# Two batch halves run half a stage apart through attention and expert stages

## The chip, the core and the metric

The kernel runs on one core of a Trainium2 chip. The core has five engines with their own instruction queues: TensorE (PE: matmuls, and PEld for its weight loads), VectorE (DVE), ScalarE (ACT), GpSimd (POOL) and SyncE (SP). Each runs its queue in order; between engines there are semaphores only. The metric is the device time of one execution, in microseconds (us), here as the median of three runs. The granted clock of TensorE is given as a share of 2.4 GHz, so that 0.5 is 1.2 GHz.

## What is computed

The input x is (2, 512, 128): two batch halves of 512 tokens, each with its own 77 context rows. Eight stages are added to it in a row, each on a layer norm of what stands there:

```python
x = x + attn0(norm(x), ctx)        # 16 heads of 8, softmax over 77 keys
x = x + moe0(norm(x))              # 8 experts, top 2, gelu
x = x + attn1(norm(x), ctx)
x = x + moe1(norm(x))              # 16 experts, top 1, and a shared expert
x = x + gaussian_attn(ctx, norm(x))  # softmax * exp(-(j - p)^2 / 128), tanh([c, h] @ Wc.T)
x = x + moe2(norm(x))              # 7 experts, top 2, and a shared expert
x = x + attn3(norm(x), ctx)
x = x + local_transformer(x)       # two layers of windowed attention and a gated feed forward
```

Nothing in the first seven stages mixes the two halves; each half could go through them by itself. Within a half, routing needs all of its 512 tokens before any expert runs.

## The kernel before, in words

x lies in SBUF as 8 tiles of 128 tokens (NT = 8), half b being tiles 4b to 4b + 3 (HT = 4). The stages stand in `order`: att 0, moe 0, att 1, moe 1, l2x (the Gaussian-weighted attention), moe 2, att 2, then the local layers. Each engine's program is a function per kind of stage, called in this order, so the order of the work is written out by hand.

**Attention.** TensorE makes keys and values of both halves (`keys_values`, lines 550 to 561), ScalarE copies the values out of PSUM and GpSimd multiplies them with a head mask into `v_bd`. It makes queries of each half (L583), with a low part that VectorE adds. Then tile by tile: scores (L594), on VectorE the maximum (L1735) and the subtraction (L1738), the exponential on ScalarE (L1149), the turn of the probabilities (L607), their copy (L1155), and the products with the values (L618); `normalise` (L1745) divides. `project` (L635 and L638) is the output projection of a half, `add` puts it on x. Then come the statistics and the norm of the next stage (GpSimd takes the power -0.5 that gives rstd).

**Expert stage.** Logits come from the router, VectorE picks the top experts (`rank`), TensorE counts with triangular matrices (`ranks`, L695 to L699), and VectorE gives each token a row (`place`, ending at L1868). GpSimd scatters the normed tokens to DRAM, 128 rows per indirect DMA (L1491), eight for a half with top 2. They are padded per expert to blocks of 128 rows: 15, 19 and 14 blocks a half in the three stages (NB), in groups of four. SyncE loads the groups (`load_group`), the weights of each block (`fetch`, a ring of 9, 9 and 8) and stores the outputs (`store_group`). `stream(m, b)` is the loop over the blocks of a half: turn a group (L734), hidden product (L752 or L761), activation, output product (L778), and the copy to `ysb` (L1973). GpSimd gathers the outputs back (L1503) and VectorE adds them to x (`combine`, L1937 and L1945). Stages 1 and 2 also have a shared expert on all tokens (hidden product L713, output product L723), ahead of the streams.

**The order of the halves.** Both streams of a stage run one behind the other. The combine of half 0 is threaded into the stream of half 1, at step 8, 6 or 8 (`late_step`). The combine of half 1 follows it, and only then, from line 531 on, keys and values, turns and queries of the next attention. The Gaussian-weighted attention (L841 to L869 on TensorE, L2050 the add of its tanh) treats both halves between the second and the third expert stage.

## Time and profile before

| what | value |
|---|---|
| median of 3 runs | 868.17 us (867.56 to 868.77) |
| the profiled execution | 867.98 us |
| its span, first to last instruction | 866.2 us |
| mean granted TensorE clock | 0.884 |
| TensorE busy | 642.4 us, 74% |
| VectorE busy | 461.5 us, 53% |
| ScalarE busy | 365.1 us, 42% |
| GpSimd busy | 259.8 us, 30% |
| DMA | 74.02 MB, mean 85 GB/s |

In the profile a row of a timeline is: start, duration in us, engine, line, operation, output<-inputs, shapes, number of instructions in a row, and in brackets how long the engine had been idle and what ended that. A busy share is an average over the whole span. The stages differ: the table by stretches below shows TensorE's busy time between the marks that divide the stages. The local layers take the span from about 570 us on, with code that the change leaves alone.

### The profile page before, as it was taken

The page shows a single profiled execution, that of the slowest core. Times are in us where ns is not written, and L with a number is a line of the kernel's source. Part 1 is how long each engine was busy: PE and PEld are TensorE (multiplying, and loading weights), DVE is VectorE, ACT ScalarE, POOL GpSimd, SP SyncE. Part 2 cuts the span into 40 slices and gives each one's busy share as a digit, 9 for nine tenths or more (in the row PEclk, how much of TensorE's full clock was granted, in tenths as well). Part 3 has the DMA queues.
Part 4 walks back from the last instruction along what each step waited for, and adds up shares of the span by engine and source line. Part 5 has one row for each costly group of instructions (what it writes and reads, how often), then busy time and mean ns, then how long its engine had stood idle before and what let it go on. Part 6 is the DMA issues. An engine that isn't in the chain of part 4 may idle for free.

```text
span 866.2 us, 12292 instructions
## 1 busy us (share of the span) xinstructions
PE 642.4 (74%) x4229; PEld 550.3 (64%) x4229; DVE 461.5 (53%) x1187; ACT 365.1 (42%) x765; POOL 259.8 (30%) x228
## 2 busy tenths in 40 slices
PE   5887189737898777368699827987897758777875
PEld 4586189735785466245699716965776547656764
DVE  6784601317866433346333367668876746467432
ACT  2552066413743132022322125636776626645632
POOL 5100600336001201204303171237665066036200
PEclk9898589887998998768899878989999979999987
DMA  5040759520000568303598310111010000010000
GB/s 220 1 116 1 263 167 348 187 79 3 1 1 5 152 173 229 95 1 125 202 321 288 104 31 0 56 52 29 19 25 7 13 13 19 1 25 18 1 14 13
DMA packets 52904, 74.02 MB, mean 85 GB/s; under 512 B 4892, under 2 KB 40298, under 8 KB 52586
## 3 DMA queue, kind: packets, MB, share of 16 engines
q1 hardware_dynamic: 50282, 67.97, 25.0%
q0 software_dynamic: 2560, 5.25, 1.9%
q8 instruction: 35, 0.57, 0.3%
q14 instruction: 27, 0.22, 0.1%
HBM read 57.61 MB, written 11.93 MB: 80 GB/s over the span
## 4 chain that ended last, share of the span: by engine, by line
PE 43%; DVE 20%; issue 11%; ACT 9%; POOL 9%; DMA 7%; SPq 2%; DVEq 0%; POOLq 0%; ACTq 0%
PE ps L618 5%; PE ps L778 4%; PE ps L761 3%; POOL yg L1503 3%; PE ps L607 2%; PE ps L713 2%; PE ps L752 2%; POOL rn L1528 2%; DMA y_rows<-ysb 2%; DMA yg<-y_rows,pos 2%; DVE e_sb L1738 2%; DVE mx L1735 2%; PE ps L561 2%; PE ps L723 2%; PE ps L955 2%
## 5 line engine op out<-in xcount | busy, mean ns | idle before, releaser
L1443 POOL TENSOR_TENSOR rstd<-ve,mhalf 128x4 f32<-128x4 f32 x20 | 20.6, 1029 | 260.6 <-DVE ve L1586 260.6
L1503 POOL DMA_INDIRECT yg<-y_rows,pos x40 | 38.4, 959 | 169.4 <-issue 127.9
L778 PE MATMUL ps<-wring,prod 128*128 128x128 f32 (+1 forms) x484 | 70.9, 287 | 12.8 <-DVE ysb L1973 8.3
L778 PEld LDWEIGHTS ps<-wring,prod 128*128 128x128 f32 (+1 forms) x484 | 63.4, 201 | 14.7 <-issue 7.8
L618 PE MATMUL ps<-v_bd,pT 128*128 128x144 f32 x480 | 64.1, 290 | 1.6 <-ACT pT L1155 1.6
L1528 POOL TENSOR_TENSOR rn<-ssq,mhalf 128x16 f32<-128x16 f32 x16 | 46.5, 2906 | 60.9 <-DVE ssq L2093 60.1
L618 PEld LDWEIGHTS ps<-v_bd,pT 128*128 128x128 f32 x480 | 61.4, 193 | 2.3 <-ACT pT L1155 2.3
L1973 DVE COPY ysb<-ps 128x128 f32<-128x128 f32 x96 | 26.0, 286 | 64.4 <-PE ps L778 60.0
L1965 DVE TENSOR_TENSOR prod<-gate,ps 128x384 f32<-128x384 f32 (+2 forms) x48 | 23.7, 493 | 66.1 <-ACT gate L1260 63.6
L1260 ACT ACTIVATE gate<-ps 128x384 f32<-128x384 f32 (+2 forms) x48 | 21.2, 442 | 69.7 <-PE ps L761 42.5
L1155 ACT ACTIVATE pT<-ps 128x512 f32<-128x512 f32 (+1 forms) x72 | 35.2, 520 | 28.6 <-PE ps L607 28.3
L607 PE MATMUL ps<-cst,e_sb 128*128 128x128 f32 x240 | 36.8, 287 | 10.4 <-ACT e_sb L1149 7.6
L1253 ACT ACTIVATE prod<-ps,b1s 128x128 f32<-128x128 f32 x120 | 33.9, 372 | 24.5 <-PE ps L752 24.5
L761 PE MATMUL ps<-xsT,wring 128*128 128x128 f32 x336 | 44.2, 285 | 0.0
L761 PEld LDWEIGHTS ps<-xsT,wring 128*128 128x128 f32 x336 | 42.2, 202 | 0.0
L1735 DVE TENSOR_REDUCE mx<-ps 128x16 f32<-128x1232 f32 x24 | 34.6, 1441 | 12.1 <-PE ps L594 12.0
L2111 DVE TENSOR_REDUCE sum<-ps 128x4 f32<-128x512 f32 x32 | 22.0, 688 | 33.5 <-ACT ps L1340 33.1
L1149 ACT ACTIVATE e_sb<-e_sb 128x1232 f32<-128x1232 f32 x24 | 29.5, 1231 | 23.3 <-DVE e_sb L1738 23.2
L909 PE MATMUL ps<-cst,qk 128*128 128x128 f32 x128 | 21.4, 293 | 23.9 <-POOL qk L1539 21.5
L535 PE MATMUL ps<-w_hi,x_hi 128*128 128x512 f32 x48 | 24.5, 511 | 19.1 <-DVE r L2083 5.8
L1340 ACT ACTIVATE ps<-ps,nb 128x128 f32<-128x128 f32 x128 | 35.6, 343 | 6.8 <-DVE nb L2105 6.4
L1491 POOL DMA_INDIRECT xs_rows<-xn,pos x32 | 31.1, 973 | 22.6 <-DVE pos L1868 13.7
(282 smaller groups left out, 1699.9 us busy)
## 6 DMA issues: line engine op xcount, KB each, us to landing
wring<-in_w SPq DMA_DIRECT2D x29, 544.0 KB, 5.8
wring<-in_w SPq DMA_DIRECT2D x30, 512.0 KB, 5.9
wring<-in_w SPq DMA_DIRECT2D x38, 192.0 KB, 2.9
xsl<-xs_rows SPq DMA_DIRECT2D x20, 256.0 KB, 4.9
y_rows<-ysb SPq DMA_DIRECT2D x20, 256.0 KB, 4.1
v_mix<-v_all SPq DMA_DIRECT2D x28, 128.0 KB, 2.2
xs_rows<-xsl SPq DMA_DIRECT2D x8, 256.0 KB, 3.5
w_raw<-in_w SPq DMA_DIRECT2D x2, 768.0 KB, 4.7
```

What stands on the lines that cost most here:

```text
L607: last = pe.transpose(bank[4 + n % 2][:, (c % 4) * P:(c % 4 + 1) * P], e_sb[:, t % 2, c * P:(c + 1) * P], ident)
L618: last = pe.matmul(bank[7][:, 0:VW], pT[:, t % 2, c * P:(c + 1) * P], v_bd[:, (t // HT) * NC + c, :, :].rearrange("p h d -> p (h d)"), sta ...
L761: last = pe.matmul(bank[hid_bank(m, n) + up][:, c * P:(c + 1) * P], w[:, c0:c0 + P], xb, start=True, stop=True)
L778: last = pe.matmul(y_of(nb_), a, w[0:r, c0 + c * P:c0 + (c + 1) * P], start=(c == 0), stop=(c == CH[m] - 1))
L1149: act.activation(e_sb[:, t % 2, 0:H * L], e_sb[:, t % 2, 0:H * L], ACT.Exp).then_inc(s["exp_done"], 1)
L1155: act.activation(pT[:, t % 2, 4 * k * P:4 * k * P + w], bank[4 + n % 2][:, 0:w], ACT.Copy)\
L1253: last = act.activation(acts[:, n % 3, c * P:(c + 1) * P], bank[hid_bank(m, n)][:, c * P:(c + 1) * P], ACT.Gelu, bias=b1s[:, b, j, c:c + 1])
L1340: last = act.activation(e, e, ACT.Exp, bias=nb3[:, u % 2, k:k + 1])
L1491: pool.indirect_dma_start(xs_rows[b][:, :], bass.IndirectOffsetOnAxis(pos[:, b, k * HT + t:k * HT + t + 1], 0), src, None).then_inc(s_sc[b ...
L1503: pool.indirect_dma_start(yg[:, k, t, :], None, y_rows[b][0:NB[m] * P, :], bass.IndirectOffsetOnAxis(pos[:, b, k * HT + t:k * HT + t + 1], ...
L1528: pool.tensor_tensor(rn[:, n % 2, :], ssq[:, n % 2, :], mhalf[:, 0:2 * LH], ALU.pow).then_inc(s["pool_rn"], 1)
L1735: then(dve.tensor_reduce(m, sp_, AX.X, ALU.max))
```

## The change

Attention 0 still treats both halves. From there on half 1 runs half a stage behind half 0:

- The tail of attentions 0 and 1 also does the router, ranks and places of half 0 of the following expert stage; those of half 1 stand in the first steps of stream (m, 0).
- The shared expert of half 1 stands between the two streams of stages 1 and 2.
- Attentions 1 and 2 start with the queries of half 0 right behind the last stream. On VectorE combine and statistics of half 1 stand behind tile 2. On TensorE the turn, the queries and the first scores of half 1 stand behind the turn of tile 3 (`late_half`). Both halves use the same four PSUM banks for queries.
- `project(0)` stands ahead of the turn of tile 6.
- Keys and values are made one stage earlier, and VectorE masks the values straight from PSUM (`values_placed`), in place of a ScalarE copy and GpSimd products. GpSimd's memset of the ones in `qs` is done once for all and once more in stage 2, for the part that other tiles overlie.
- The Gaussian-weighted attention of half 0 follows stream (1, 1). That of half 1 has its scores ahead of stream (2, 0) and the rest in its steps 0 to 3.
- SyncE issues weight fetches block by block, and the group loads behind the stores. Loads of half 1 wait until the second last group of half 0.
- A norm stands between the two rounds of a scatter (`between`), and `combine(2, 0)` moves to step 3.

Core of the diff, the SyncE program, the helpers for semaphore counts and TensorE first:

```diff
...
+            if (j, b) in ((L2_HEAD, 1), (MOE_HEAD[2], 0)):
+                return 2 * L2_HEAD + 3 if b else 2 * L2_HEAD + 2
             return 2 * j + b + 1
 
+        def added(stage, b):
+
+            if (stage, b) in ((("moe", 1), 1), (("l2x", 0), 0)):
+                return before[("l2x", 0)] + (1 if b else 0)
+            return before[stage] + b + 1
...
+                    for j in groups[m][q]:
+                        n = NB[m] * b + j
+                        while fetched < min(B * NB[m], n + 1 + RING[m]) and (fetched < NB[m] or n >= NB[m] - 5):
+                            fetch(m, fetched)
+                            fetched += 1
                     store_group(m, b, q)
+                    while loaded < min(len(both), k + 4) and (loaded < nq or k >= nq - 2):
+                        load_group(m, *both[loaded])
+                        loaded += 1
...
+                else:
+                    m = i - 1 if i == 1 else 2
+                    pe.wait_ge(s["e_taken"], block_base[m, 1] + NB[m])
 
                 def queries(b):
 
                     pe.wait_ge(s["xhi_ready"], half_at(j, b))
-                    if b == 1:
+                    if b == 1 and i == 0:
                         pe.wait_ge(s["brow_ready"], i + 1)
+                    if b == 1 and i > 0:
+                        pe.wait_ge(s["sub_done"], NT * i + HT)
                     for g in range(G):
-                        pe.matmul(bank[4 * b + g][0:96, :], aw[:, i, 96 * g:96 * g + 96], half(acc, b), start=True, stop=True)\
+                        pe.matmul(bank[(4 * b if i == 0 else 0) + g][0:96, :], aw[:, i, 96 * g:96 * g + 96], half(acc, b), start=True, stop=True)\
...
+                if i == 0:
+                    queries(1)
                 for t in range(NT):
-                    if t + 1 < NT:
+                    late_half = i > 0 and t == HT - 1
+                    if t + 1 < NT and not late_half:
                         scores(t + 1)
+                    if t == 6:
+                        project(0)
                     turn(t, (0, 1))
+                    if t == 7 and i in ahead:
+                        turn_x(ahead[i], ahead[i], 0)
                     if t > 0:
                         values(t - 1)
-                    turn(t, (2,))
                     if t == 5:
                         turn_out(0)
-                    if t == 6:
-                        project(0)
+                    turn(t, (2,))
+                    if late_half:
+                        turn_x(j, j, 1)
+                        queries(1)
+                        scores(t + 1)
...
-                if i in ahead:
-                    pe.wait_ge(s["x_added"], before[("att", i)] + 1)
-                    turn_x(ahead[i], ahead[i], 0)
                 if i == 2:
                     turn_stream(0)
+                else:
+                    router(i, 0)
                 turn_out(1)
+                if i < 2:
+                    ranks(i, 0)
                 project(1)
...
+                    stream(1, 0, {1: lambda: ranks(1, 1), 3: l2_map})
+                    shared_hidden(1, 1, range(SHARED[1]))
+                    shared_out(1, 1)
+                    pe.wait_ge(s["sh_added"], 2)
+                    stream(1, 1, {2: lambda: turn_x(L2_HEAD, L2_HEAD, 0)})
+                    l2_scores(0)
+                    l2_turn(0)
+                    l2_context(0)
+                    l2_out(0)
...
+                    pe.wait_ge(s["e_taken"], block_base[2, 0])
+                    turn_x(MOE_HEAD[2], MOE_HEAD[2], 0)
+                    router(2, 0)
+                    shared_hidden(2, 0, range(2))
+                    ranks(2, 0)
+                    shared_hidden(2, 0, range(2, SHARED[2]))
+                    shared_out(2, 0)
+                    pe.wait_ge(s["sh_added"], 3)
+                    keys_values(2)
+                    turn_x(L2_HEAD, L2_HEAD, 1)
+                    l2_scores(1)
+                    pe.wait_ge(s["v_ready"], 3 * VG)
+                    pe.wait_ge(s["brow_ready"], 3)
+                    stream(2, 0, {0: lambda: l2_turn(1), 1: lambda: l2_context(1), 2: lambda: l2_out(1),
+                                  6: lambda: second_head(2), 7: lambda: router(2, 1), 9: lambda: ranks(2, 1)})
+                    shared_hidden(2, 1, range(SHARED[2]))
+                    shared_out(2, 1)
+                    pe.wait_ge(s["sh_added"], 4)
+                    stream(2, 1, {7: lambda: turn_x(ATT_HEAD[2], ATT_HEAD[2], 0)})
...
```

GpSimd and VectorE:

```diff
...
+                    if k == 1 and between:
+                        norm(*between)
...
+                scatter(m, 0, ((MOE_HEAD[0], (1,)), None, (L2_HEAD, (1,)))[m])
+                if m > 0:
+                    norm(MOE_HEAD[m], (1,))
+                scatter(m, 1)
                 if m == 2:
-                    norm(MOE_HEAD[m], (0,))
-                norm(MOE_HEAD[m], (1,))
-                scatter(m, 0)
-                scatter(m, 1)
+                    pool.wait_ge(s["sh_added"], 4)
+                    pool.memset(qs[96:P, 0:2, :].bitcast(F32), 1.0).then_inc(s["pool_set"], 1)
+                    pool.wait_ge(s["pool_set"], 4)
                 gather(m, 0)
                 norm(after_moe[m], (0,))
+                if m == 1:
+                    norm(MOE_HEAD[2], (0,))
                 gather(m, 1)
+                if m != 1:
+                    norm(after_moe[m], (1,))
...
+
+                for vg in range(VG):
+                    dve.wait_ge(s["v_ps"], VG * i + vg + 1)
+                    src = bank[V_BANK[vg]].rearrange("p (c h d) -> p c h d", c=4, h=H)
+                    m = cst[:, C_VM + 4 * vg * H:C_VM + 4 * (vg + 1) * H].rearrange("p (c h) -> p c h", c=4)
+                    dve.tensor_tensor(v_bd[:, 4 * vg:4 * vg + 4, :, 0:DK], src,
+                                      m.unsqueeze(3).to_broadcast([P, 4, H, DK]), ALU.mult).then_inc(s["v_ready"], 1)
...
+                    if i > 0 and t == HT - 1:
+                        normal(jh, 1)
+                    if t == 7 and i in ahead:
+                        normal(ahead[i], 0)
                     if t >= 2:
                         normalise(t - 2)
+                    if i > 0 and t == 2:
+                        if i == 2:
+                            weigh(2, 1)
+                        combine(2 * (i - 1), 1)
+                        statistics(1, added(("moe", 2 * (i - 1)), 1))
+                        variance(1, 6)
+                    if i > 0 and t == HT - 1:
+                        query_low(1)
                     if i == 0 and t == 2:
                         tables()
                     if i == 0 and t == 3:
                         window()
-                    if t == 7:
+                    if t == 6:
                         add(0)
-                        if i in ahead or i == 2:
-                            dve.wait_ge(s["x_added"], before[("att", i)] + 1)
-                            statistics(0)
-                            variance(0, 6)
+                        statistics(0, added(("att", i), 0))
+                        variance(0, 6)
...
+                else:
+                    rank(i, 0)
+                    if i == 1:
+                        weigh(1, 0)
+                        scale(0)
+                    place(i, 0)
...
+                    stream(1, 0, {1: lambda: place(1, 1), 4: l2_map})
+                    shared(1, 1, range(SHARED[1]))
+                    add_shared(1, 1)
+                    combine(1, 0)
+                    next_norm(1)
+                    stream(1, 1, {1: lambda: normal(L2_HEAD, 0)})
+                    l2_mask(0)
+                    l2_weights(0)
+                    l2_add(0)
...
+                    normal(MOE_HEAD[2], 0)
+                    rank(2, 0)
+                    shared(2, 0, range(2))
+                    place(2, 0)
+                    shared(2, 0, range(2, SHARED[2]))
+                    add_shared(2, 0)
+                    combine(1, 1)
+                    statistics(1, added(("moe", 1), 1))
+                    variance(1, 6)
+                    keys_full(2)
+                    values_placed(2)
+                    normal(L2_HEAD, 1)
+                    l2_mask(1)
+                    keys_split()
+                    l2_weights(1)
+                    weigh(2, 0)
+                    stream(2, 0, {3: lambda: l2_add(1), 5: lambda: normal(MOE_HEAD[2], 1), 8: lambda: rank(2, 1),
+                                  9: lambda: place(2, 1), 11: lambda: keys_stacked(range(2)),
+                                  12: lambda: keys_stacked(range(2, HG))})
+                    shared(2, 1, range(SHARED[2]))
+                    add_shared(2, 1)
+                    stream(2, 1, {3: lambda: combine(2, 0), 4: lambda: next_norm(2), 5: lambda: normal(ATT_HEAD[2], 0)})
...
```

The next rows show how the instructions stand. On TensorE, at the passage from the first expert stage to the second attention, before (L778 is the output product of a block, L550 and L561 are keys and values, L542 is a turn of x, L583 are queries, L594 scores):

```order
L778 MATMUL ps<-wring,prod 128x128 x12
L550 MATMUL ps<-ctxT,aw 96x154 x4
L554 MATMUL ps<-aw,vec 1x128
L561 MATMUL ps<-aw,ctx_rep 128x128 x12
L542 MATMUL ps<-cst,xn 128x128 x4
L561 MATMUL ps<-aw,ctx_rep 128x128 x8
L583 MATMUL ps<-acc,aw 96x512 x4
L542 MATMUL ps<-cst,xn 128x128 x4
L594 MATMUL ps<-k_st,qs 128x308 x4
```

and after (L822 is the output product of a block, L611 are queries, L624 scores, L637 turns of probabilities):

```order
L822 MATMUL ps<-wring,prod 128x128 x12
L611 MATMUL ps<-acc,aw 96x512 x4
L624 MATMUL ps<-k_st,qs 128x308 x8
L637 MATMUL ps<-cst,e_sb 128x128 x10
L624 MATMUL ps<-k_st,qs 128x308 x4
L637 MATMUL ps<-cst,e_sb 128x128 x8
L648 MATMUL ps<-v_bd,pT 128x144 x10
```

Keys, values and the turn of x have left the place between the last block and the queries.

On VectorE, at tiles 2 and 3 of the second attention, before (L1735 is the maximum, L1738 the subtraction, L1745 and L1746 normalise a tile):

```order
L1735 TENSOR_REDUCE mx<-ps 128x16
L1738 TENSOR_TENSOR e_sb<-ps,mx 128x1232
L1745 RECIPROCAL rsum<-ps 128x16
L1746 TENSOR_TENSOR on<-ps,rsum 128x128
L1735 TENSOR_REDUCE mx<-ps 128x16
L1738 TENSOR_TENSOR e_sb<-ps,mx 128x1232
```

and after (L1815, L1818, L1825 and L1826 are the same four, L2042 is the combine of half 1, L1651 to L1658 its statistics, L1664 its norm):

```order
L1818 TENSOR_TENSOR e_sb<-ps,mx 128x1232
L1825 RECIPROCAL rsum<-ps 128x16
L1826 TENSOR_TENSOR on<-ps,rsum 128x128
L2042 SCALAR_TENSOR_TENSOR x<-yg,g_k,x 128x128 x8
L1651 BN_STATS stats<-x 128x6 x4
L1656 BN_AGGR mv<-stats 128x2 x4
L1658 TENSOR_SCALAR ve<-mv 128x4
L1815 TENSOR_REDUCE mx<-ps 128x16
L1818 TENSOR_TENSOR e_sb<-ps,mx 128x1232
L1664 TENSOR_SCALAR xn<-x,mv,rstd 128x128 x4
L1825 RECIPROCAL rsum<-ps 128x16
L1826 TENSOR_TENSOR on<-ps,rsum 128x128
```

Seventeen instructions on half 1 (L2042 to L1658) now stand between tile 2 and the maximum of tile 3, and four (L1664) behind the subtraction of tile 3, ahead of the next division.

On TensorE, at the passage between the two streams of the third expert stage, before (L761 is the hidden product, L778 the output product, L734 the turn of a group):

```order
L761 MATMUL ps<-xsT,wring 128x128 x6
L778 MATMUL ps<-wring,prod 128x128 x3
L761 MATMUL ps<-xsT,wring 128x128 x6
L778 MATMUL ps<-wring,prod 128x128 x6
L734 MATMUL ps<-cst,xsl 128x128 x4
L761 MATMUL ps<-xsT,wring 128x128 x12
```

and after (L805, L822 are the same products, L755 and L767 hidden and output product of the shared expert):

```order
L822 MATMUL ps<-wring,prod 128x128 x3
L805 MATMUL ps<-xsT,wring 128x128 x6
L822 MATMUL ps<-wring,prod 128x128 x6
L755 MATMUL ps<-acc,wring 128x512 x4
L755 MATMUL ps<-acc,wring 96x512 x2
L767 MATMUL ps<-wring,sha 128x128 x12
L778 MATMUL ps<-cst,xsl 128x128 x8
L805 MATMUL ps<-xsT,wring 128x128 x12
```

The shared expert of half 1 now stands between the last block of half 0 and the turn of the next group.

## Rows read from the trace of the kernel before

**Rows 1.** The page, part 4: the chain that ended last, by engine.

```profile
PE 43%; DVE 20%; issue 11%; ACT 9%; POOL 9%; DMA 7%; SPq 2%; DVEq 0%; POOLq 0%; ACTq 0%
```

**Rows 2.** TensorE by stretches: us, length, busy (instructions), clock, DMA share, GB/s.

```profile
182.00:209.00 27.00, 9.64 (x54) 0.68 0.21 56
209.00:261.00 52.00, 46.21 (x316) 1.00 0.00 1
302.00:353.00 51.00, 37.70 (x265) 0.93 0.68 192
353.00:391.00 38.00, 16.09 (x71) 0.64 0.10 27
491.00:570.00 79.00, 56.66 (x372) 0.87 0.14 45
713.00:717.00 4.00, 3.97 (x20) 0.63 0.00 0
```

**Rows 3.** Timeline of VectorE, 180 to 200 us: start, us, instruction, [idle before it, releaser].

```profile
181.91 0.29 DVE L1973 COPY ysb<-ps 128x128 f32<-128x128 f32 x1 [0.60 <-PE ps L778]
...
196.45 1.53 DVE L1945 SCALAR_TENSOR_TENSOR x<-yg,g_k,x 128x128 f32<-128x128 f32 x5 [2.17 <-DMA yg<-y_rows,pos]
```

**Rows 4.** Timeline of TensorE, 198 to 229 us.

```profile
198.08 2.34 PE L550 MATMUL ps<-ctxT,aw 128*96 128x154 f32 x8 [16.21 <-issue]
...
209.09 1.10 PE L583 MATMUL ps<-acc,aw 128*96 128x512 f32 x2 [0.69 <-ACT ytmp L1130]
...
214.32 0.83 PE L594 MATMUL ps<-k_st,qs 128*128 128x308 f32 x4 [1.12 <-DVE qs L1725]
...
222.00 1.06 PE L607 MATMUL ps<-cst,e_sb 128*128 128x128 f32 x8 [2.84 <-ACT e_sb L1149]
...
226.08 2.62 PE L618 MATMUL ps<-v_bd,pT 128*128 128x144 f32 x20
```

**Rows 5.** Timeline of VectorE at 386 us.

```profile
386.26 0.69 DVE L2050 TENSOR_TENSOR x<-x,th 128x512 f32<-128x512 f32 x1 [9.49 <-ACT th L1309]
```

**Rows 6.** Chain of waits, 60 to 120 us: start, us, what.

```profile
66.03 0.41 PE ps L635 x2
...
76.17 0.27 DVE rsum L1745
...
90.59 1.32 POOL xs_rows L1491
```

**Rows 7.** Groups by line: busy us, mean ns | idle before, releaser.

```profile
L1738 DVE TENSOR_TENSOR e_sb<-ps,mx 128x1232 f32<-128x1232 f32 x24 | 34.6, 1441 | 0.8
...
L1735 DVE TENSOR_REDUCE mx<-ps 128x16 f32<-128x1232 f32 x24 | 34.6, 1441 | 12.1 <-PE ps L594 12.0
...
L1149 ACT ACTIVATE e_sb<-e_sb 128x1232 f32<-128x1232 f32 x24 | 29.5, 1231 | 23.3 <-DVE e_sb L1738 23.2
```

**Rows 8.** Timeline of TensorE at six places.

```profile
286.26 3.68 PE L713 MATMUL ps<-acc,wring 128*128 128x512 f32 x8
...
301.55 0.66 PE L734 MATMUL ps<-cst,xsl 128*128 128x128 f32 x4 [0.78 <-DVE x L1925]
...
377.03 2.08 PE L869 MATMUL ps<-alT,ctx_n 77*128 77x512 f32 x2 [0.68 <-ACT alT L1304]
...
413.90 2.94 PE L723 MATMUL ps<-wring,sha 128*128 128x128 f32 x24 [1.93 <-DVE sha L1920]
...
454.79 0.60 PE L734 MATMUL ps<-cst,xsl 128*128 128x128 f32 x4
...
713.03 1.12 PE L909 MATMUL ps<-cst,qk 128*128 128x128 f32 x4 [3.99 <-POOL qk L1539]
```

**Rows 9.** Scatter of token rows, L1491: DMA from issue to landing.

```profile
DMA to landing us min/median/max: 2.5/4.3/5.7
```

**Rows 10.** Timeline of GpSimd at 461 us.

```profile
461.78 0.98 POOL L1503 DMA_INDIRECT yg<-y_rows,pos  x1 [40.53 <-issue]
```

**Rows 11.** Gather of expert outputs, L1503: all its instructions, ns min/median/max.

```profile
L1503 POOL DMA_INDIRECT yg<-y_rows,pos x40: 940/955/1003, 152.3 to 503.2; - x40
```

596 lines of the change are left out of this document (284 added, 312 removed).

## The prediction

> **What bounds the kernel now.** I read the chain of waits first: of the chain that ended last only 43% is TensorE, 20% VectorE, and 27% (issue, GpSimd, DMA) is waiting for routing traffic [rows 1]. Then the table by stretches of TensorE: from 182 to 570 us every second stretch is a join between two stages in which TensorE is poorly filled. 182 to 209 has 9.6 us of work in 27, 353 to 391 has 16.1 in 38, 491 to 570 has 56.7 in 79 [rows 2]. Within a join the timeline of VectorE and TensorE shows why: the first expert stage's last block is copied at 182.2, the second half's combine waits for its gathered rows until 196.5, TensorE resumes at 198.1, and the queries start at 209.1 [rows 3, 4]. The half that was finished long before waits with it. The change starts the finished half at once, so I price it join by join, each stretch from its first event before to the same event after. Everything behind 570 us is unchanged code; I move it as a block.
>
> The profiled execution took 867.98 us (span 866.2), the median of the timed runs is 868.17: the difference is 0.02%, so the sum is made against 867.98 and stands for the median too.
>
> **The start and the first expert stage: about +1 us.** The value tiles are now masked by VectorE straight from PSUM, five operations of 128x512; a VectorE operation on such a tile from PSUM takes 0.69 us (the add at 386.26 [rows 5]), so 3.5 us stand ahead of the normalisation and the key tiles, of which I take 3.1 as exposed in the first attention; the ScalarE copies (0.60 each, two of them on the path) and all of GpSimd's masks go. Its bounds are +1.4 (key work hidden) and +3.5. In its tail, project(0) moves from behind tile 6's turn to ahead of it. A projection is 8 pieces of 0.41 = 3.3 us [rows 6], VectorE waits for it, adds and takes statistics (2.2 us), and only then takes the last tile's maximum (1.44) and subtraction (1.44), with the exponential 1.23 behind [rows 7]. TensorE had 0.87 + 2.45 + 0.2 us of other work there before it; so the last values end 3.4 us later. Against this, half 0's router no longer stands behind them. Before, 14.4 us lie between the end of the last values (76.2, where VectorE takes them up) and the first scatter (90.6) [rows 6], of which project(1), its add, statistics and normal took 8; now the last values end at 76.2 + 3.1 + 3.4 = 82.7, and normalise, rank, counts, place and issue follow, 6.6: 89.3, that is -1.3. A norm among the eight transfers of the scatter adds 1.05, and the ranks and the turn inside the first expert stream 1.1. Sum +0.8.
>
> **First join (182.2 to 209.1): -26.5.** Queries of half 0 need only the last copied block and tables already made in the stream. So 26.9 us become 0.4 [rows 3, 4].
>
> **Second attention (209.1 to 260.8, 51.7 us): +19.3.** Four terms. (a) The fill: before, first values start 17.0 us after the queries [rows 4]; with the second half's queries and their 2.7 us of low parts gone it is 15.0: -2.0. (b) At tile 2 VectorE now does combine(.,1) and statistics, 2.8 + 1.5 = 4.3 us, in a period of 4.3 us of which it uses 2 x 1.44 [rows 7] + 0.55: +4.1 with nothing else to cover it. The gathered rows are there: before they landed 14.3 us after the stream's last copy [rows 3], and VectorE gets to tile 2's end at 18.5. (c) The break between tiles 3 and 4: turn_x 0.66, ScalarE's copy 0.6, then from queries to scores 5.2 us [rows 4], scores 0.83, maximum and subtraction 2.9, exponential 1.23, turn 0.87: 12.6 us from one turn to the next values where 1.7 stood, +10.9. Nothing lies beside it, since values(3) is queued behind turn(4). (d) The tail as above with the turn and normal of the next stage: +3.4. Sum +16.3. The breaks also leave TensorE idle for 4.7 us (ahead of turn(3)) and 4.2 us (ahead of turn(4)). After a gap of 3.99 us [rows 8] the stretch 713 to 717 shows a clock of 0.63 [rows 2], between the lower level (1.2 GHz, 0.5) and the upper (2.4 GHz, 1): 0.37 of 4 us lost, so two such gaps cost 1.5 us each: +3.0. The Trainium skill (TensorE: Matmul & The Clock Gate, Part 1) says that "the default state is throttled, and activity releases the throttle", and the row agrees. By it the three joins that close would give back a cold start each; they lie inside the stretches that are replaced whole, so the sum by the rule is the same less at most 1.5 us for each.
>
> **Second expert stage.** 260.8 to the first turned group at 301.55 [rows 8], 40.8 us: only half 0 is routed and only its shared expert stands ahead. Router 1.0, rank 1.9, weigh and scale 1.4, place 2.2, first scatter 0.3 later, its last transfer starts 3.8 after that and lands 6.9 later (an estimate; landing alone has a median of 4.3 and a maximum of 5.7 [rows 9]), the load of the group 4.3: 21.8, so -19.0. TensorE's own 18 us fit beside it. The stream, 302 to 353 with 37.7 us busy in 51 [rows 2], is split: half 0 takes 19 blocks at 0.8 + 2.0 to turn the groups + 5 for place(1,1), rank and scale on VectorE in its first steps = 22.2; the shared expert of half 1 now stands alone between the streams, 4 x 1.73 us of hidden products (two take 3.68 together [rows 8]), 1.3 latency, 3.8 out, 0.7 add = 12.7; the second stream, with its weights prefetched during that, 20.4. 55.3 against 51.1: +4.2. The gather of half 0 lands 9.5 after the last store, inside the 12.7.
>
> **Gaussian-weighted attention, 352.7 to 390.7 (38.0 us, 16.1 busy [rows 2]): -19.7.** For half 0 alone, right behind the stream, in series: scores 0.9, mask 2.0, exp 0.5, weights 1.7, turn 1.1, copy 0.6, context product 2.08 [rows 8], copy 0.6, output products 3.4, tanh 0.6, add 0.69 [rows 5], statistics 1.5, rstd 1.1, normal 1.1 = 17.9, and 0.4 of issue: 18.3. The gather and half 1's part are gone from this place.
>
> **Third expert stage.** 391 to the first block at 424: two shared products instead of one stand ahead of the ranks (+1.9), and the norm of half 1's attention is queued on GpSimd among half 0's eight scatters and waits for a shared output, a combine and statistics (+3.4): +5.3. Stream 0 was 31 us (to the last group's turn at 454.79 [rows 8]); l2_turn, l2_context, l2_out, a turn, a router and ranks add 5 us of TensorE, two more table loads of 1.28 and place add 2: +7.0. Then 3 x 1.73 + 1.3 + 2.9 + 0.7 = 10.2 for the shared expert and 2.0 for turning groups: +12.2. The second stream's combine(2,0) moves from step 8 to step 3, that is to some 19 us behind the first stream. Before, the gather started at 461.78 [rows 10], some 7 us after the first stream, and its last rows were used 21 us after it; now a memset of qs (1.75) waits for sh_added(4) and stands ahead of it, so they land 25 behind: a stall of 7, the same as the 7 that stood there, -0.8 by the nearer start of the blocks, and +1.5 for the clock. Sum +25.2 with the +5.3.
>
> **Last join and third attention, 491.7 to 570 (79 us, 56.7 busy [rows 2]): -7.2.** 0.5 + 67.6 (51.7 + 15.9, no next stage's turn in the tail) + 3.0 = 71.1 against 78.3.
>
> **Sum**: 0.8 - 26.5 + 19.3 - 19.0 + 4.2 - 19.7 + 25.2 - 7.2 = -22.9. 867.98 - 22.9 = 845. Bounds of what the trace doesn't show: the threaded pieces and place in three streams 0 (all hidden) to +22 (each TensorE and VectorE microsecond exposed, I take 13); the break per attention 8 to 18 (I take 15 with its clock); the order of SP -3 to +6 (0); cold clock -6 (the joins win back) to +6. So 832 to 858 is the forecast's own range.
>
> **Rivals.**
> A, cleaner: the threaded work hides and the combines of step 3 and tile 2 find slack. For it: in the streams VectorE is busy 14 to 26 us in 67 to 69. Against: place is a chain, not a load. 13 + about 5 less: 827.
> B, the breaks are worse: values(3) and the restart meet the lower clock for longer, and at tile 2 VectorE waits for the gather. Each attention 6.5 more: 858.
> C, slower than before: SP issues half 1's group load, which waits for half 1's scatter, ahead of the last weight fetches and the last store of half 0. In the third stage I expect that scatter 7 us behind the store's time already. If it holds SP for 10 us more in every one of the three stages, every gather, combine and join behind it slides: 845 + 30 = 875. It decides from 8 us a stage on. Against it: in the first stage the scatter ends some 6 us before block 11.
> D, GpSimd starved: gathers that ran beside an idle VectorE (185 to 195) now run beside attention. If each of the 16 in the two attentions took the 0.7 us of one tile operation more, combine would come 6 us late in each: 857. The gather's own row speaks against it: all 40 took 0.94 to 1.0 us [rows 11], beside a busy and an idle VectorE alike. The Trainium skill (SBUF — State Buffer, Who interferes with whom) has this as a rule for copies, casts and tensor_scalar; by it the maximum (a reduce) is harmless.
>
> Chances: forecast 0.49, A 0.22, B 0.18, C 0.07, D 0.04. 0.2% (1.7 us) is what a measurement can tell from no change. Faster 0.91, within it 0.02, slower 0.07, nearly all C. The range that leaves out no more than 2 in 10 is 824 to 866.
>
> **What would show it.** Right: queries of the second attention within 1 us of the stream's last copy near 184; in both later attentions one gap of TensorE near 4 us between tile 3 and tile 4, and 15 us from values(2) to values(3); the first stream of stage two starting about 22 us after the last values; the Gaussian half in 16 to 19 us; a stall of TensorE of 5 to 8 us early in the last stream. Wrong: a gap in front of the queries, a store of a stream's last group more than 8 us behind its last copy (C), or streams no longer than before (A).

## The result and the profile after

The changed kernel took a median of 891.04 us (four timed runs, 880.72 to 893.04) against 868.47 for the kernel before in the same comparison: ratio 1.0223, 95% interval 1.0137 to 1.0308. The forecast was 845, range 824 to 866. A second comparison, told below, gave 891.83 and 1.0242 (1.0192 to 1.0293). Both intervals lie above 1: the change made the kernel slower.

The profiled execution is the quickest of these runs: 880.72 us, span 878.9, mean granted clock 0.889; it is 10.3 us below the median. Its page first: busy shares, the chain of waits, and the group of the turned token groups. The last line is the same group in the kernel before.

```profile
PE 657.0 (75%) x4229; PEld 564.6 (64%) x4229; DVE 464.6 (53%) x1202; ACT 357.1 (41%) x750; POOL 228.5 (26%) x165
...
PE 42%; DVE 22%; issue 13%; ACT 8%; POOL 7%; DMA 5%; SPq 2%; DVEq 0%; POOLq 0%; ACTq 0%
...
L778 PE MATMUL ps<-cst,xsl 128*128 128x128 f32 x96 | 19.8, 337 | 36.3 <-DMA xsl<-xs_rows 30.2
...
L734 PE MATMUL ps<-cst,xsl 128*128 128x128 f32 x96 | 17.1, 304 | 21.6 <-DMA xsl<-xs_rows 14.6 <-issue 4.0 <-ACT xsT L1231 2.3
```

TensorE is busy for 657.0 us where it was 642.4, and nothing in its work has grown: it is the same 4229 matmuls. The mean clock is even a little higher (0.889 against 0.884), but it is a mean over idle time too. By the clock records of the two traces 149 us of TensorE's busy time fall at the lower level, where it was 121 us. These 28 us at half the clock do what 14 us would do at the full one, which is about the 14.6 us by which the busy time has grown. The chain by engine is nearly that of [rows 1]. New are the waits of L778, which turns a group of token rows once `xsl` is loaded, and TensorE stood for 36.3 us ahead of it, 30.2 of them released by the load `xsl<-xs_rows`. In the kernel before the same 96 instructions (L734) stood 21.6 us, 14.6 of them for the load, all in one wait at the first group of the first stage.

The stretches of TensorE after, cut at the same events as [rows 2] (columns as there):

```profile
185.00:257.00 72.00, 54.42 (x320) 0.88 0.08 22
257.00:279.00 22.00, 18.07 (x94) 0.92 0.45 132
279.00:360.00 81.00, 51.82 (x336) 0.89 0.43 125
360.00:379.00 19.00, 7.90 (x30) 0.54 0.14 45
379.00:503.00 124.00, 101.71 (x733) 0.89 0.54 170
503.00:576.00 73.00, 55.04 (x311) 0.86 0.16 49
```

The join of [rows 2, 3] at 182 to 209 is gone; the second attention has 54.4 us of work in 72 where it had 46.2 in 52. The table sets the spans beside the forecast. "Streams" is from the first turned group to the scores of the Gaussian-weighted attention.

| stretch, by the same events | before | after | change | forecast |
|---|---|---|---|---|
| start to the last copy of the first expert stage | 182.2 | 185.1 | +2.9 | +0.8 |
| first join, to the queries | 26.9 | 0.1 | -26.8 | -26.5 |
| second attention | 51.7 | 71.8 | +20.1 | +19.3 |
| last values to first turned group of stage two | 40.8 | 22.4 | -18.3 | -19.0 |
| streams of stage two | 51.2 | 80.3 | **+29.1** | +4.2 |
| Gaussian-weighted attention | 38.1 | 19.1 | -19.0 | -19.7 |
| third expert stage | 100.9 | 124.2 | +23.3 | +25.2 |
| third attention | 78.2 | 73.4 | -4.8 | -7.2 |
| the local layers | 296.2 | 302.6 | **+6.3** | 0 |
| sum | | | +12.7 | -22.9 |

Seven rows came within 2.5 us of their forecast. Two did not: the streams of the second expert stage cost 25 us more, and the unchanged local layers 6.

The last events of the forecast's list, on the timeline of TensorE of the changed kernel:

```profile
185.12 3.67 PE L611 MATMUL ps<-acc,aw 128*96 128x512 f32 x8 [0.38 <-DVE ysb L2070]
...
211.81 1.97 PE L637 MATMUL ps<-cst,e_sb 128*128 128x128 f32 x8 [4.17 <-ACT e_sb L1212]
213.57 3.23 PE L648 MATMUL ps<-v_bd,pT 128*128 128x144 f32 x20
...
230.31 3.39 PE L648 MATMUL ps<-v_bd,pT 128*128 128x144 f32 x20
...
279.32 0.66 PE L778 MATMUL ps<-cst,xsl 128*128 128x128 f32 x4
...
478.75 1.65 PE L822 MATMUL ps<-wring,prod 128*128 128x128 f32 x6 [7.01 <-DVE prod L2062]
```

The queries stand at 185.12, behind an idle time of 0.38 us (where they stood behind a join [rows 4]). The gap ahead of the turn of tile 3 is 4.17 us (4.7 forecast). The second gap, near 4 us between tile 3 and tile 4, is not there as one: TensorE is idle there in three pieces of 0.69, 1.65 and 3.01 us. From values(2) to values(3) it is 16.7 us (15 were forecast), the first group of stage two is turned 22.4 us behind the last values, the Gaussian half takes 19.1 us (16 to 19), and the stall early in the last stream is 7.01 us.

### The profile page after: what moved, and what is told of

It reads as the page before. It is cut to its first block, busy times and chain, and to the rows that moved or that the text cites. A ratio compares the mean times of both kernels' runs of the same rounds, so it can differ in the third digit from the quotient of the medians.

```text
span 878.9 us, 12232 instructions
## 1 busy us (share of the span) xinstructions
PE 657.0 (75%) x4229; PEld 564.6 (64%) x4229; DVE 464.6 (53%) x1202; ACT 357.1 (41%) x750; POOL 228.5 (26%) x165
## 3 DMA queue, kind: packets, MB, share of 16 engines
q1 hardware_dynamic: 50282, 67.97, 25.2%
## 4 chain that ended last, share of the span: by engine, by line
PE 42%; DVE 22%; issue 13%; ACT 8%; POOL 7%; DMA 5%; SPq 2%; DVEq 0%; POOLq 0%; ACTq 0%
PE ps L648 4%; PE ps L822 4%; DVE e_sb L1818 3%; DVE mx L1815 3%; PE ps L805 3%; PE ps L796 3%; DMA xsl<-xs_rows 2%; PE ps L586 2%; POOL rn L1603 2%; PE ps L637 2%; ACT e_sb L1212 2%; PE ps L611 2%; PE ps L1018 2%; PE ps L557 2%; PE ps L755 2%
## 5 line engine op out<-in xcount | busy, mean ns | idle before, releaser
L822 PE MATMUL ps<-wring,prod 128*128 128x128 f32 (+1 forms) x484 | 72.8, 292 | 15.5 <-DVE prod L2062 11.6
L822 PEld LDWEIGHTS ps<-wring,prod 128*128 128x128 f32 (+1 forms) x484 | 65.0, 205 | 17.8 <-DVE prod L2062 15.8
L648 PE MATMUL ps<-v_bd,pT 128*128 128x144 f32 x480 | 69.0, 303 | 1.6 <-ACT pT L1218 1.6
L648 PEld LDWEIGHTS ps<-v_bd,pT 128*128 128x128 f32 x480 | 66.7, 207 | 2.3 <-ACT pT L1218 2.3
L2062 DVE TENSOR_TENSOR prod<-gate,ps 128x384 f32<-128x384 f32 (+2 forms) x48 | 23.6, 492 | 69.6 <-ACT gate L1330 67.9
L637 PE MATMUL ps<-cst,e_sb 128*128 128x128 f32 x240 | 41.8, 316 | 18.8 <-ACT e_sb L1212 16.7
L1559 POOL DMA_INDIRECT xs_rows<-xn,pos x32 | 32.6, 1019 | 59.5 <-DVE pos L1962 51.2
L637 PEld LDWEIGHTS ps<-cst,e_sb 128*128 128x128 f32 x240 | 33.0, 163 | 23.4 <-ACT e_sb L1212 20.2
L778 PE MATMUL ps<-cst,xsl 128*128 128x128 f32 x96 | 19.8, 337 | 36.3 <-DMA xsl<-xs_rows 30.2
L805 PE MATMUL ps<-xsT,wring 128*128 128x128 f32 x336 | 44.2, 284 | 0.0
L805 PEld LDWEIGHTS ps<-xsT,wring 128*128 128x128 f32 x336 | 42.1, 201 | 0.5 <-issue 0.5
L1815 DVE TENSOR_REDUCE mx<-ps 128x16 f32<-128x1232 f32 x24 | 34.5, 1440 | 13.5 <-PE ps L624 13.5
L972 PE MATMUL ps<-cst,qk 128*128 128x128 f32 x128 | 22.5, 304 | 25.7 <-POOL qk L1614 23.6
L624 PE MATMUL ps<-k_st,qs 128*128 128x308 f32 x96 | 22.1, 357 | 23.7 <-DVE e_sb L1818 15.9
```

What stands on the lines that cost most here:

```text
L637: last = pe.transpose(bank[4 + n % 2][:, (c % 4) * P:(c % 4 + 1) * P], e_sb[:, t % 2, c * P:(c + 1) * P], ident)
L648: last = pe.matmul(bank[7][:, 0:VW], pT[:, t % 2, c * P:(c + 1) * P], v_bd[:, (t // HT) * NC + c, :, :].rearrange("p h d -> p (h d)"), sta ...
L805: last = pe.matmul(bank[hid_bank(m, n) + up][:, c * P:(c + 1) * P], w[:, c0:c0 + P], xb, start=True, stop=True)
L822: last = pe.matmul(y_of(nb_), a, w[0:r, c0 + c * P:c0 + (c + 1) * P], start=(c == 0), stop=(c == CH[m] - 1))
L1559: pool.indirect_dma_start(xs_rows[b][:, :], bass.IndirectOffsetOnAxis(pos[:, b, k * HT + t:k * HT + t + 1], 0), src, None).then_inc(s_sc[b ...
L1815: then(dve.tensor_reduce(m, sp_, AX.X, ALU.max))
```

## Where the streams stood

Timeline of TensorE in the streams of the changed kernel, the turns of a group that waited:

```profile
142.06 1.11 PE L778 MATMUL ps<-cst,xsl 128*128 128x128 f32 x4 [6.65 <-DMA xsl<-xs_rows]
...
165.32 0.90 PE L778 MATMUL ps<-cst,xsl 128*128 128x128 f32 x3 [3.92 <-DMA xsl<-xs_rows]
...
300.15 0.90 PE L778 MATMUL ps<-cst,xsl 128*128 128x128 f32 x3 [6.24 <-DMA xsl<-xs_rows]
...
341.43 1.11 PE L778 MATMUL ps<-cst,xsl 128*128 128x128 f32 x4 [4.94 <-DMA xsl<-xs_rows]
...
351.55 0.90 PE L778 MATMUL ps<-cst,xsl 128*128 128x128 f32 x3 [5.33 <-DMA xsl<-xs_rows]
```

and the queue of SyncE around the fourth of them:

```profile
330.34 6.66 SPq L479 DMA_DIRECT2D wring<-in_w  x4
337.05 0.43 SPq L497 DMA_DIRECT2D y_rows<-ysb  x1
337.52 0.51 SPq L490 DMA_DIRECT2D xsl<-xs_rows  x1
...
346.93 0.44 SPq L497 DMA_DIRECT2D y_rows<-ysb  x1
347.41 0.51 SPq L490 DMA_DIRECT2D xsl<-xs_rows  x1
```

Read them together. SyncE issues four weight fetches from 330.3 to 337.0; each waits until a block is done. Then comes the store of the group, which waits for its last copy. Only then, at 337.5, comes the load that TensorE has been waiting for since 336.5, and TensorE goes on at 341.4. In the kernel before the load stood ahead of the store and one group earlier (SyncE, same stage):

```profile
326.93 0.43 SPq L474 DMA_DIRECT2D xsl<-xs_rows  x1
327.41 0.51 SPq L481 DMA_DIRECT2D y_rows<-ysb  x1
...
331.34 0.44 SPq L474 DMA_DIRECT2D xsl<-xs_rows  x1
331.82 0.51 SPq L481 DMA_DIRECT2D y_rows<-ysb  x1
```

The diff had both lines. The forecast counted SyncE's order as 0 us with bounds of -3 to +6.

## Experiments

All kernels of this section were compared with the kernel before on the same chip. The table is the map; times are medians in us, and kernels with one run have no interval.

| kernel | median | ratio to before (95%) |
|---|---|---|
| changed kernel again | 891.83 | 1.0242 (1.0192 to 1.0293) |
| load ahead of the store | 886.58 | 1.0145 (1.0081 to 1.0209) |
| load ahead and one group earlier | 868.48 | 0.9929 (0.9891 to 0.9966) |
| SyncE as before the change | 883.64 | 1.0125 (1.0073 to 1.0177) |
| early load + combine(0,0) later | 863.21 | one run |
| early load + combine(2,0) later | 857.27 | one run |
| early load + combine(1,0) in the stream | 864.77 | one run |
| early load + all three | 849.45 | 0.9794 (0.9756 to 0.9831) |
| + GpSimd's split later | 844.34 | 0.9689 (0.9639 to 0.9739) |
| + extra products | 840.48 | 0.9643 (0.9592 to 0.9694) |
| + old SyncE loop in stages one and two | 843.11 | 0.9700 (0.9656 to 0.9744) |

### The changed kernel again

> The changed kernel once more, for a second trace, because its timed runs lie at 880.7 once and at 890 to 893 four times, with mean granted clocks of 0.889 and 0.874. Theory 1 (the loss is the late loads of token groups): the stalls of TensorE on xsl are again about 30 us in sum, and the time is 880 to 893. Theory 2 (the clock makes the difference between the runs): at 890 the same instructions wait for the same things, and the 10 us lie in stretches with a lower granted clock.

Measured: 889.41 to 896.05, the traced one 889.41 at a clock of 0.875. The waits for `xsl` are 32.1 us (30.2 in the first trace), at the same five places. Its events run late by 2.7 us at the second attention's queries, 5.0 at its last values, 7.9 at the first group of stage two, and 8.8 from the end of that stage to the end of the third attention: the 9 us arise in the first third of the kernel. TensorE over the second attention and the join behind it, the first trace:

```profile
185.00:257.00 72.00, 54.42 (x320) 0.88 0.08 22
257.00:290.00 33.00, 25.39 (x157) 0.95 0.37 110
```

and the second, cut at the same events:

```profile
187.00:262.00 75.00, 57.72 (x324) 0.84 0.07 21
262.00:295.00 33.00, 26.74 (x143) 0.84 0.33 96
```

Clock 0.88 and 0.95 in the one, 0.84 and 0.84 in the other, with the same work. So theory 2 holds for the difference between two runs of one kernel. The waits of theory 1 are there in both traces; what they cost against the kernel before is for the next experiments. The timed runs of the early-load kernel go the same way on the whole: 858.07 us at 0.898, 862.75 at 0.891, and 867 to 870 at 0.880 to 0.886.

### SyncE: the store, the distance, the old loop

The edit of the first, and of the second with its third line:

```diff
-                    store_group(m, b, q)
                     while loaded < min(len(both), k + 4) and (loaded < nq or k >= nq - 2):
                         load_group(m, *both[loaded])
                         loaded += 1
+                    store_group(m, b, q)
...
-                    while loaded < min(len(both), k + 4) and (loaded < nq or k >= nq - 2):
+                    while loaded < min(len(both), k + 5) and (loaded < nq or k >= (1, 2, 2)[m]):
```

> SyncE issues each group load just ahead of the store of the group before, with the same count of groups ahead; nothing else moves. Theory 1a (the load is late because it stands behind the store, which waits for the last copied block): most of the 30.2 us of TensorE's waits for xsl go, 860 to 870 us. Theory 1b (it is late because it is issued one group later than before, behind the weight fetches, each of which waits for a block to be done): the load moves by the store's own 0.5 to 1.5 us, the waits fall by at most 8 us, and the time by 3 to 8 us. Theory 2 (clock): no change, 880 to 893.

> The group load is issued ahead of the store and one group earlier, four groups ahead as before the change; the loads of half 1 may go out from the second group of half 0 in the first expert stage and from the third in the others. Theory 1: TensorE's waits for xsl fall from 30.2 us to under 6, and the time falls by 22 to 35 us, to 855 to 868. Theory 2 (the streams are long by work threaded into them, and the group loads only take over a wait that would be there anyway): under 8 us less.

Measured: with the load ahead of the store 886.58 us and 24.2 us of waits for `xsl`; with the load one group earlier as well 868.48 us and 3.0. The first is theory 1b: the place behind the store costs 6 of the 27 us of waits. Its 5.3 us by the medians (891.8 to 886.6) are less sure, since the intervals of the two ratios overlap. The distance, changed together with the gate for half 1 (from the second last group to the second or third), costs the other 21; the two were not tried apart. The group of L778 in the early-load kernel, by line:

```profile
L778 PE MATMUL ps<-cst,xsl 128*128 128x128 f32 x96 | 17.5, 308 | 9.2 <-ACT xsT L1301 4.6 <-DMA xsl<-xs_rows 3.0 <-DVE x L2019 1.6
```

The median falls by 23.3 us (891.8 to 868.5) in all, about what went of the waits against the second trace (32.1 to 3.0), and lies 0.5 us above the range that theory 1 gave. The changed kernel with this one loop mended is 0.7% faster than the kernel before. It is not yet the forecast: in this trace the streams of stage two still take 71.1 us (80.3 in the changed kernel, 55.3 forecast), those of stage one 74.0 (82.9, and 73.6 forecast).

> SyncE's whole loop as in the kernel before: all fetches of a group, then the load four groups ahead, then the store, with no gate for half 1. Rival C of the prediction (a load of half 1 that waits for its scatter holds SyncE ahead of fetches and stores): one or more of the expert stages gets a stall of TensorE on wring or ysb of 5 to 15 us, and the time is 5 to 30 us above that of the early loads with the gate. If C is nothing, the time is within 3 us of it.

Measured: 883.64 us, 15 us above the early loads with their gate. Rival C has its stall, in the third stage alone. SyncE's queue, where the next load waits 25.0 us for half 1's scatter to land, and the store and the next weight fetches stand behind it:

```profile
435.67 0.38 SPq L490 DMA_DIRECT2D xsl<-xs_rows  x1
436.10 0.50 SPq L497 DMA_DIRECT2D y_rows<-ysb  x1
437.37 3.82 SPq L479 DMA_DIRECT2D wring<-in_w  x4
```

GpSimd's last scatter, VectorE's copy and TensorE behind it in the same kernel, one row of each timeline:

```profile
433.42 0.96 POOL L1553 DMA_INDIRECT xs_rows<-xn,pos  x1 [0.30 <-issue]
```

```profile
439.58 0.29 DVE L2064 COPY ysb<-ps 128x128 f32<-128x128 f32 x1 [14.06 <-DMA y_rows<-ysb]
```

```profile
442.19 2.90 PE L799 MATMUL ps<-xsT,wring 128*128 128x128 f32 x12 [15.69 <-issue]
```

The chain reads from row to row: scatter issued at 433.4, load of its rows at 435.7, the late store at 436.1, and VectorE's copy, which waited 14.06 us for that store's buffer, at 439.6. TensorE, idle for 15.69 us, goes on later still, at 442.2. The first weight fetch behind the store was issued at 437.37 and landed 4.7 us later, at 442.1. So weights are the likelier last wait, though the profile names no releaser here. Store and fetches were late by the same load. So a gate for half 1 is needed in the third stage. What the change paid for its loop was the late group load in the first two stages; in the third only the first group waits, for 1.94 us.

### The combines that hold VectorE

With the loads early, the largest gaps of TensorE in the streams are 5.5 us (159.7 to 165.2), 5.1 (319.9 to 325.0) and 7.8 (459.5 to 467.3). VectorE's timeline at the third:

```profile
460.29 0.35 DVE L2042 SCALAR_TENSOR_TENSOR x<-yg,g_k,x 128x128 f32<-128x128 f32 x1 [3.96 <-DMA yg<-y_rows,pos]
...
465.21 1.52 DVE L2042 SCALAR_TENSOR_TENSOR x<-yg,g_k,x 128x128 f32<-128x128 f32 x5 [0.85 <-DMA yg<-y_rows,pos]
466.65 0.54 DVE L2062 TENSOR_TENSOR prod<-gate,ps 128x384 f32<-128x384 f32 x1
```

The product of the block (L2062) is queued behind the combine (L2042), which waits for gathered rows. The change did not bring all of this. In the kernel before, whose combines stand at step 8 of the first and third stage, TensorE has a gap too:

```profile
167.19 2.05 PE L778 MATMUL ps<-wring,prod 128*128 128x128 f32 x8 [5.36 <-DVE ysb L1973]
...
478.38 1.65 PE L778 MATMUL ps<-wring,prod 128*128 128x128 f32 x6 [3.47 <-DVE prod L1965]
```

So the gap of the first stage is an old one, and of the third stage's 7 us half is. Three edits, alone and together:

```diff
-stream(0, 1, {8: lambda: combine(0, 0), 9: lambda: next_norm(0), 10: lambda: normal(ATT_HEAD[1], 0), ...
+stream(0, 1, {10: lambda: combine(0, 0), 11: lambda: next_norm(0), 12: lambda: normal(ATT_HEAD[1], 0), ...
...
-combine(1, 0)
-next_norm(1)
-stream(1, 1, {1: lambda: normal(L2_HEAD, 0)})
+stream(1, 1, {1: lambda: combine(1, 0), 2: lambda: next_norm(1), 3: lambda: normal(L2_HEAD, 0)})
...
-stream(2, 1, {3: lambda: combine(2, 0), 4: lambda: next_norm(2), 5: lambda: normal(ATT_HEAD[2], 0)})
+stream(2, 1, {8: lambda: combine(2, 0), 9: lambda: next_norm(2), 10: lambda: normal(ATT_HEAD[2], 0)})
```

The turns and copies on TensorE and ScalarE go with them.

> On top of the early loads: in the first expert stage the combine of half 0 goes from step 8 to step 10 of the second stream, its statistics, norm, turn and copy two steps later too. In the early-load kernel VectorE waits there 4.0 + 2.1 + 0.8 us for gathered rows and TensorE has a gap of 5.5 us (159.7 to 165.2). Theory 1 (VectorE's queue is held by rows not yet there): the gap goes, the queries of the second attention start 4 to 6 us earlier, at 173.5 to 175.5 where they started at 179.3. Theory 2 (what waits is the stream itself, whatever stands in VectorE's queue): within 1.5 us of 179.3.

Measured: the queries at 173.3. The streams, from the first turned group to the queries, take 68.5 us where they took 74.0: -5.5, theory 1. This is gained over the kernel before as well.

> On top of the early loads: in the third expert stage the combine of half 0 goes from step 3 back to step 8, as in the kernel before, norm to 10, turn and copy to 12. TensorE has a gap of 7.8 us there now (459.5 to 467.3), with VectorE waiting 7.8 us for gathered rows. Theory 1: the gap goes, and the second stream (from the last shared product to the queries of the third attention) gets 6 to 8 us shorter. Theory 2: under 2 us. The time itself 859 to 864 by theory 1, of which one look shows little.

Measured: 857.27 us; from the turn of the third stage's norm to the queries of the third attention 115.9 us instead of 124.5: -8.6, a little more than forecast.

> On top of the early loads: in the second expert stage the combine of half 0 goes from ahead of the second stream into its step 1, statistics to 2, norm to 3, turn and copy to 5. VectorE waits 6.4 us for gathered rows at 322.4 now, and TensorE has a gap of 5.1 us. Theory 1: the gap shrinks to 1 to 3 us (step 1 comes some 3 us later and the rows land at the same time), the stream gets 2 to 4 us shorter. Theory 2: under 1 us.

Measured: the streams of stage two 65.7 us instead of 71.1: -5.4, more than the 2 to 4 expected. By step 1 the rows had landed, and nothing waited.

> All three combines moved, on top of the early loads. Theory 1 (each wait is one of its own): the three gaps of 5.5, 5.1 and 7.8 us go but for 2 us, the time is 851 to 856, 1.5% to 2.3% under the kernel before. Theory 2 (waits move along: what is gained in a stream is lost to the next wait or to the clock): 860 to 868.

Measured: 849.45 us, six runs from 846.87 to 854.90, 1.6 us below the range of theory 1. The three gaps are gone but for 1.9 us in the first stage. 5.5 + 8.6 + 5.4 = 19.5 us from three single traces stand beside 19.0 us by the medians; in this kernel's own trace the three stretches are 4.8, 6.9 and 5.3 us shorter, 17.0 in sum. So theory 1 holds: the waits are independent in the main, and little of them moved along.

### GpSimd beside VectorE in the local layers

The local layers were unchanged code, and cost 6.3 us more. Timelines of VectorE and of GpSimd in the kernel before:

```profile
660.45 1.52 DVE L1573 TENSOR_TENSOR x_lo<-ytmp,x_hi 128x512 fp32r<-128x512 f32 x1 [1.09 <-ACT x_hi L1197]
```

```profile
657.99 3.43 POOL L1450 TENSOR_TENSOR w_lo<-w_raw,w_hi 128x1536 fp32r<-128x1536 f32 x1
```

and in the changed kernel:

```profile
667.69 3.13 DVE L1645 TENSOR_TENSOR x_lo<-ytmp,x_hi 128x512 fp32r<-128x512 f32 x1 [1.08 <-ACT x_hi L1267]
...
749.95 0.69 DVE L1645 TENSOR_TENSOR x_lo<-ytmp,x_hi 128x512 fp32r<-128x512 f32 x1 [1.09 <-ACT x_hi L1267]
```

```profile
666.85 3.42 POOL L1530 TENSOR_TENSOR w_lo<-w_raw,w_hi 128x1536 fp32r<-128x1536 f32 x1
```

The same subtraction on VectorE (both inputs in SBUF) takes 0.69 us alone, 1.52 in the kernel before and 3.13 after. In both it ends 0.55 us behind the end of GpSimd's operation: 661.97 behind 661.42, 670.82 behind 670.27. What changed is only that GpSimd's operation starts 0.84 us ahead of it and no longer 2.46.

```diff
                     if n == NT - 1:
+                        pool.wait_ge(s["xlo_ready"], low_at("ff", 0))
                         split_w3(1, 0)
                         split_w3(1, 1)
```

> On top of the three moved combines: GpSimd's split of the second layer's weights (128x1536) waits until VectorE has made x_lo of the first feed forward (128x512). In the kernel before, that VectorE operation took 1.52 us with a GpSimd split starting 2.5 us ahead of it, in the changed kernel and all its variants 3.13 us with the split starting 0.84 us ahead; alone it takes 0.69 us. Theory 3 (VectorE is held while GpSimd works on its 128x1536): 0.69 us, the gap of TensorE of 4.16 us behind it falls to 1.7 us, the clock ahead stays up, and the time falls by 2.5 to 5 us, from 849.5 to 845 to 847. Rival (the 3.13 us come from something else, such as where x_lo lies): it stays 3.1 us and the time is the same.

Measured: VectorE's and GpSimd's rows with the wait.

```profile
636.31 0.69 DVE L1646 TENSOR_TENSOR x_lo<-ytmp,x_hi 128x512 fp32r<-128x512 f32 x1 [1.08 <-ACT x_hi L1267]
```

```profile
637.08 3.46 POOL L1530 TENSOR_TENSOR w_lo<-w_raw,w_hi 128x1536 fp32r<-128x1536 f32 x1 [1.56 <-DVE x_lo L1646]
```

0.69 us: theory 3 holds for the operation. For the time it holds in part. TensorE's gap behind it falls from 4.16 to 1.72 us, as forecast. But the way from this operation to the end of the next long gap of TensorE (at 677.7, then 676.2) shrinks by 1.0 us only. That gap is ended by GpSimd, whose operation now ends 1.1 us later; whether this is the reason was not tested. The medians differ by 5.1 (849.45 to 844.34), and since the runs of either kernel spread over 8 to 10 us, how much of that is due to the edit stays open. The Trainium skill (SBUF — State Buffer, Who interferes with whom) says that a VectorE instruction with two SBUF inputs contends with a GpSimd instruction that reads SBUF, and that the one that issues second is blocked. By that rule x_lo, held until the GpSimd operation ends, would then need its own 0.69 us; the rows above agree nearly, with 0.55 us behind that end in both.

### Extra products where TensorE waits

```diff
                     l2_scores(0)
+                    for _ in range(5):
+                        pe.matmul(bank[5], l2w[:, 0:P], half(acc, 0), start=True, stop=True)
                     l2_turn(0)
                     l2_context(0)
                     l2_out(0)
+                    for _ in range(5):
+                        pe.matmul(bank[5], l2w[:, 0:P], half(acc, 0), start=True, stop=True)
```

> The same, and TensorE does five extra products of 128x512 into an unused bank behind the scores of the Gaussian-weighted attention of half 0 and five more behind its output products, where it waits 4.4 and 5.3 us for VectorE; their results are used by nothing. Theory 2 (the idle time costs clock, and the clock costs time behind it): the granted clock of these 19 us rises from 0.66, and the stretch from its scores to the turn of the next norm gets 1 to 3 us shorter. Rival (the stage is bound by VectorE and ScalarE, and what the clock takes lies beside them): the stretch stays within 0.7 us of 18.9, or gets longer by the rest of an extra product.

Measured: windows of TensorE over the Gaussian-weighted attention of half 0, without the products:

```profile
334.00:353.00 19.00, 7.96 (x31) 0.68 0.14 45
```

and with them:

```profile
336.00:353.00 17.00, 14.32 (x56) 1.00 0.19 61
```

The clock of the stretch goes from 0.68 to 1.00, and it shrinks from 19.1 to 16.0 us, 3.1 us with ten products more in it. The context product, which is on its path, takes 1.12 us instead of 2.08 [rows 8]:

```profile
343.27 1.12 PE L876 MATMUL ps<-alT,ctx_n 77*128 77x512 f32 x2 [0.68 <-ACT alT L1354]
...
345.40 0.39 PE L883 MATMUL ps<-l2w,acc 128*128 128x128 f32 x2
```

By the medians 3.9 us (844.34 to 840.48); the intervals of the ratios overlap. The Trainium skill (TensorE: Matmul & The Clock Gate, What's actually happening) says that activity releases the throttle; by that, useless work may be worth its time where TensorE waits anyway, and this stretch agrees, from the lower level to the upper.

### The old SyncE loop in the first two stages

The edit puts the kernel before's loop under `if m < 2:` and leaves the gated one for the third stage.

> On top of the last one: SyncE's loop of the kernel before in the first two expert stages, the gated one in the third. With the old loop the two streams of the first stage took 72.5 us against 74.0 with the gated early one (first turned group to queries), and those of the second stage 67.6 against 71.1. Theory 1 (what held SyncE was half 1's scatter in the third stage alone; elsewhere the gate itself costs late fetches): 3 to 6 us less, 834 to 838. Rival (with the combines moved the streams end at their own pace in both orders): within 2 us of 840.5.

Measured: 843.11 us, 840.49 to 848.98. Theory 1 falls. The rival's range (within 2 us of 840.5) is missed by 0.6 us, but the intervals of the two ratios overlap: with the combines moved the two orders are the same within what the runs tell. The best kernel stays the one before it: 840.48 us, 3.6% below the kernel before and, by the ratios, 5.8% below the changed one.

## Why the forecast was wrong, step by step

- **"The order of SP -3 to +6 (0)": the step that failed.** It was mis-sized by 23 us (891.8 to 868.5 with this loop alone mended). The forecast read the new loop only for the wait that it avoids, half 1's scatter, and not for what it puts ahead of the group loads: a fetch for each block of the group and the store. The stream's length was taken as blocks times their pitch, as if tokens were always there. Stage two lost most: 16.5 us of its 25 stand in the three waits at 300, 341 and 351.
- **The two streams of stage two were also priced too short.** With loads and combines mended they take 65.8 us for 55.3 forecast: 27.2 for the first (22.2), 15.0 for the shared expert (12.7), 23.6 for the second (20.4). The forecast took 13 us for threaded pieces of all stages, within bounds of 0 to 22; here they are short by some 10. Which piece costs it was not tried.
- **The other steps held.** The joins gave back 26.8, 18.3 and 19.0 us (26.5, 19.0, 19.7 forecast), the second attention cost 20.1 (19.3), the third stage 23.3 (25.2). So the mechanism of the change is what the forecast says, and rivals A (streams no longer than before) and B (each attention 6.5 us more) fall. The value masks were read from an add that has no input in PSUM [rows 5]; the masks themselves take 0.68 us where 0.69 was taken, so that is luck.
- **Rival C had the right queue and the wrong wait.** The old loop shows its stall, 15.7 us in one stage, but the changed kernel does not have it. The time passed C's 875 by another wait in the same queue.
- **The combines.** The third stage's stall was forecast as "7, the same as the 7 that stood there". It is 7.01, but 3.47 stood there, so 3.5 us were missed inside a stage that came out 1.9 us under its forecast. In the second stage the forecast has the gathers land in time, and the move of this combine gave 5.4 us. The 5.5 us of the first stage were no miss: the kernel before has that gap.
- **The memset in front of the last gather: priced right, and it did not matter.** It takes 1.80 us (1.75 forecast), and GpSimd then waits 3.7 us more for the store that the gather reads (450.0 to 453.7 in the early-load kernel, 3.2 in the changed one).
- **"Everything behind 570 us is unchanged code; I move it as a block": wrong by 6.3 us.** Its instructions are the same, its phase against GpSimd is not. The 1.6 us more of one subtraction (3.13 for 1.52) are shown. TensorE's products behind it then take 0.41 us where they took 0.28, for 4 us, and the clock over the 40 us from there is 0.85 where it was 0.94. The rest was not settled.
- **Start and first stage: +2.9 for +0.8, from two errors that cancel in part: luck.** The first stream started 7.5 us earlier (102.2 for 109.7, forecast the same). The last values ended at 80.0 and not at 82.7 as forecast, so that the first scatter went out at 85.8 and not at 89.3; from the eighth scatter to the first turned group it took 6.2 us where it took 9.9, for which there was no term. Then the streams took 10.4 us more (1.1 forecast), with 11.7 us of waits for `xsl`.
- **Rival D fell.** The 40 gathers take 956 ns on average, beside attention too, where their median was 955 [rows 11].
- **The clock.** What the forecast counted for it lies inside the attentions, which cost 0.8 and 2.4 us more than forecast. What was not counted is that the changed kernel meets the lower level in other places from run to run: its runs spread from 880.7 to 896.1, those of the kernel before from 867.6 to 876.5. The forecast's sum from one profile stands for a median only where that spread is small.

Together: by the two profiled runs the change cost 12.7 us where -22.9 was forecast, 35.6 us apart. 24.9 of them lie in the streams of stage two, 6.3 in the local layers, 3.2 in the two attentions and 2.1 at the start; the other rows take back 1. The median lies 10 us higher still, 891 for 845, and the second trace puts its 9 us down to the clock.

## What to carry to other kernels

When the order of a DMA queue changes, list for every load what now stands ahead of it and what each of those waits for, and compare the landing with the first use: a load that is one group late costs as much as a serial stage gained. A threaded step that waits holds everything queued behind it on its engine, so place it by the landing of its data. Mend these before judging a reordering: this one was 2.2% slower as it stood and 3.6% faster with the group loads and three combines put elsewhere, a split delayed and ten idle products added. The 3.6% is not what the reordering is worth: none of these edits was tried on the kernel before, which has the first stage's wait (5.36 us) and a held subtraction (1.52 us for 0.69) too.
